# First products in the order in which their operands are made, V's low part on another engine, and a later turn of one unit's rows

## The diff under test

The first K product waits for each high part and each low part of x where it uses it, with the low part of x last in each channel part. The first Q product does all products with the high weight first. VectorE makes V's low weights, which GpSimd made. ScalarE makes V's high weights after it has copied K's result, and the second of the middle parts before it copies the direct keys. The direct queries go between the second and the last third of the V job. The second half's V transposes (`VT`) go to cycle 0 from cycle 6, and Q's jobs after it keep their cycles. The rows of unit 1 are turned inside cycle 2, after its first piece of scores, where they were turned at the end of cycle 1.

```diff
--- before.py
+++ after.py
@@ -118,7 +118,7 @@
               (("Q", 0, 2), 9), (("K", 1, 0), 11), (("V", 1, 0), 14)]
     JOBS = [job for job, _ in PLAN_A]
     NJOB_A = len(JOBS)
-    LATER = [("Q", 0, 3), ("Q", 1, 0), ("VT", 1, 0), ("Q", 1, 1), ("WE", 0, 0), ("Q", 1, 2), ("WE", 0, 1),
+    LATER = [("VT", 1, 0), ("Q", 0, 3), ("Q", 1, 0), ("Q", 1, 1), ("WE", 0, 0), ("Q", 1, 2), ("WE", 0, 1),
              ("Q", 1, 3), ("WE", 0, 2), ("WE", 0, 3)]
     JOBS += LATER
     JOB = {job: n for n, job in enumerate(JOBS)}
@@ -143,7 +143,7 @@
 
 
     STEPS = [(kind, b, 0) for b in range(TB) for kind in ("T1a", "T1b", "T2", "WO", "T3", "FF")]
-    FILL = dict(zip((2, 5, 6, 8, 10, 11, 13, 14, 16, 19), LATER))
+    FILL = dict(zip((0, 2, 5, 8, 10, 11, 13, 14, 16, 19), LATER))
     for n, job in enumerate(STEPS):
         b, k = divmod(n, 6)
         at = ((0, 2, 5, 7, 10, 13) if b < TB - 1 else (0, 1, 3, 6, 9, 11))[k]
@@ -616,9 +616,6 @@
             pool.wait_ge(sel_ready, 12)
             constant(nc.gpsimd.memset(KS[ROWS:NROW, :, :].rearrange("p g t -> p (g t)").bitcast(F32), ONE_ONE), 5)
             constant(nc.gpsimd.memset(VX[:, :, :, HD:2 * HD], 1.0), 6)
-            pool.wait_ge(wv_high, 1)
-            nc.gpsimd.tensor_tensor(WQ[:, 1, :, D + KD:D + 2 * KD], wv_raw,
-                                    WQ[:, 0, :, D + KD:D + 2 * KD].bitcast(F32), ALU.subtract).then_inc(wv_split, 1)
             wq_low(1)
             wq_low(2)
             wq_low(3)
@@ -819,14 +816,14 @@
             for c in range(NC):
                 x_high_half(0, c)
             wq_high_half(0)
+            act_job(JOB["K", 0, 0])
             act.wait_ge(wv_in, 16)
             nc.scalar.activation(WQ[:, 0, :, D + KD:D + 2 * KD], wv_raw, ACT.Copy).then_inc(wv_high, 1)
-            act_job(JOB["K", 0, 0])
             middle_part(0)
             wq_high_half(1)
             act_job(JOB["Q", 0, 0])
+            direct_keys()
             middle_part(1)
-            direct_keys()
             wq_high_half(2)
             wq_high_half(3)
             for j in (0, 2):
@@ -855,6 +852,8 @@
                     act.wait_ge(scores, e + 1)
                     nc.scalar.activation(PB[:, cyc % NP_BUF, k, :], PS[:, score_bank(e), :], ACT.Exp, scale=SCALE)\
                         .then_inc(probs, 1)
+                    if k == 0 and cyc == rows_cycle(1) + 1:
+                        turn_rows(1)
                     kind, b, _ = FILL.get(cyc - 2, ("", 0, 0))
                     if k == 0 and kind == "WO":
                         first_norm(b)
@@ -871,7 +870,7 @@
                     context_high(b, MISC_BANK[job])
                 if kind == "T3":
                     x1_high(b, MISC_BANK[job])
-                if cyc in ROWS_AT:
+                if cyc in ROWS_AT and ROWS_AT[cyc] > 1:
                     turn_rows(ROWS_AT[cyc])
                 if cyc in WO_HIGH_AT:
                     wo_high_half(WO_HIGH_AT.index(cyc))
@@ -955,6 +954,11 @@
                     s = m % 2
                     nc.vector.tensor_tensor(rest[:, s, :], bank, parts[:, s, 0, :], ALU.subtract)\
                         .then_inc(job_freed, 1)
+                    if m == 0:
+                        dve.wait_ge(wv_high, 1)
+                        nc.vector.tensor_tensor(WQ[:, 1, :, D + KD:D + 2 * KD], wv_raw,
+                                                WQ[:, 0, :, D + KD:D + 2 * KD].bitcast(F32), ALU.subtract)\
+                            .then_inc(wv_split, 1)
                     if m < 2:
                         dve.wait_ge(rest_split, m + 1)
                         dve.wait_ge(*freed(JOBS[n]))
@@ -1180,13 +1184,14 @@
             def share(part, parts, count):
                 return range(count * part // parts, count * (part + 1) // parts)
 
-            def halves(bank, lhs, rhs, part, parts, ready=None):
-
-                terms = [(c, a, b) for c in range(NC) for a, b in ((0, 0), (0, 1), (1, 0))]
+            TERMS = [(c, a, b) for c in range(NC) for a, b in ((0, 0), (0, 1), (1, 0))]
+
+            def halves(bank, lhs, rhs, part, parts, terms=TERMS, ready={}):
+
                 for k in share(part, parts, len(terms)):
                     c, a, b = terms[k]
-                    if ready is not None and (a, b) == (0, 0):
-                        pe.wait_ge(*ready(c))
+                    for wait in ready.get((c, a, b), []):
+                        pe.wait_ge(*wait)
                     last = nc.tensor.matmul(bank, lhs(a, c), rhs(b, c), start=(k == 0), stop=(k == len(terms) - 1))
                 return last
 
@@ -1203,14 +1208,28 @@
                 if kind in ("K", "V", "Q"):
                     if part == 0:
 
-                        pe.wait_ge(*{"K": (wk_split, 1), "V": (wv_split, 1), "Q": (wq_split, c + 1)}[kind])
+                        if (kind, h) not in (("K", 0), ("Q", 0)) or c:
+                            pe.wait_ge(*{"K": (wk_split, 1), "V": (wv_split, 1), "Q": (wq_split, c + 1)}[kind])
                         if kind != "K":
                             for cc in range(NC):
                                 pe.wait_ge(*x_split(h, cc))
+
+                    terms, ready = TERMS, {}
+                    if (kind, h) == ("K", 0):
+                        terms = [(cc, a, b) for cc in range(NC) for a, b in ((0, 0), (1, 0), (0, 1))]
+                        for cc in range(NC):
+                            ready[cc, 0, 0] = [(x_high, cc + 1)] + ([(wk_high, 1)] if cc == 0 else [])
+                            ready[cc, 1, 0] = [(wk_split, 1)] if cc == 0 else []
+                            ready[cc, 0, 1] = [x_split(0, cc)]
+                    if (kind, h) == ("K", 1):
+                        for cc in range(NC):
+                            ready[cc, 0, 0] = [x_split(1, cc)]
+                    if (kind, h, c) == ("Q", 0, 0):
+                        terms = [(cc, 0, b) for cc in range(NC) for b in (0, 1)] + [(cc, 1, 0) for cc in range(NC)]
+                        ready = {(0, 0, 0): [(wq_high, 1)], (0, 1, 0): [(wq_split, 1)]}
                     col = {"K": D, "V": D + KD, "Q": c * P}[kind]
                     last = halves(bank, lambda a, cc: WQ[:, a, cc, col:col + P],
-                                  lambda a, cc: XT[:, a, cc, half], part, parts,
-                                  (lambda cc: x_split(h, cc)) if kind == "K" else None)
+                                  lambda a, cc: XT[:, a, cc, half], part, parts, terms, ready)
                 elif kind == "VT":
                     if part == 0:
                         pe.wait_ge(*freed(("V", h, 0)))
@@ -1276,12 +1295,12 @@
                     pe_job(n, part)
                     for k in chunks_of_job(n, part):
                         chunk_scores(k)
+                    if JOBS[n] == ("V", 0, 0) and part == 1:
+                        direct_queries()
                     if JOBS[n] == ("V", 1, 0) and part == 1:
                         direct_rows()
                 if JOBS[n] == ("Q", 0, 0):
                     direct_keys()
-                if JOBS[n] == ("V", 0, 0):
-                    direct_queries()
             pe.wait_ge(consts, 6)
             FIRST_BEHIND = {3 + n % RING: JOBS[n] for n in range(NJOB_A - RING, NJOB_A)}
 
@@ -1351,10 +1370,12 @@
                         chunk_scores(n)
                     if j < len(pieces(cyc)):
                         piece_scores(cyc, j)
+                    if cyc == rows_cycle(1) + 1 and j == 0:
+                        turn_maxima(1)
                     filler(cyc, j)
                 if cyc:
                     accumulate(cyc - 1)
-                if cyc in ROWS_AT:
+                if cyc in ROWS_AT and ROWS_AT[cyc] > 1:
                     turn_maxima(ROWS_AT[cyc])
             pe.wait_ge(max_read, len(CHUNKS))
             pe.wait_ge(probs, SCORE_BANKS[NCYC - 1])
```

## The computation

```python
q = x @ Wq                       # 32 heads of 16
k, v = split(x @ Wkv)            # 8 groups of 16, each for 4 heads
weights = softmax(causal(q @ k.T) / 4)
x = layernorm(x + (weights @ v) @ Wo + bo)
x = layernorm(x + x @ W.T + bias + lora(x))
```

## Where the time went without the edit

| | |
|---|---|
| median of 3 runs | 342.46 us (341.93 to 342.88) |
| the profiled execution, its own time | 342.48 us |
| its span | 340.8 us |
| TensorE products busy | 323.8 us (95%) |
| VectorE busy | 257.2 us (75%) |
| ScalarE busy | 220.6 us (65%) |
| GpSimd busy | 135.9 us (40%) |
| TensorE busy from 0 to 15 us | 10.77 us |
| TensorE busy from 35 to 52 us | 14.72 us |
| TensorE busy from 100 to 300 us | 197.50 us |

### One profiled run, no edit

The page is one execution under the profiler, slowest core; times in us unless marked ns, Lnnn a source line. Parts: engine busy times, 40 slices in busy tenths (PEclk is TensorE's granted clock), DMA queues, the critical chain, the costliest instruction groups (busy, mean ns, idle before and its releaser), DMA issues.

```text
span 340.8 us, 7329 instructions
## 1 busy us (share of the span) xinstructions
PE 323.8 (95%) x2532; PEld 172.3 (51%) x2532; DVE 257.2 (75%) x786; ACT 220.6 (65%) x418; POOL 135.9 (40%) x268
## 2 busy tenths in 40 slices
PE   6899879999999999999999999999999999999993
PEld 2666444555444444454454444544545545458882
DVE  3647968989878889988889889888887961037664
ACT  4645637746748887757758768478587686962431
POOL 8855324423627675546122113120141122321553
PEclk9999999999999999999999999999999999999999
DMA  7785594773143111020010100000000000000002
GB/s 212 265 162 147 144 185 131 217 231 114 48 156 112 48 51 46 2 50 1 3 46 34 41 11 2 1 33 1 3 0 3 32 1 3 2 25 6 2 31 92
DMA packets 15563, 22.96 MB, mean 67 GB/s; under 512 B 1972, under 2 KB 9480, under 8 KB 15528
## 3 DMA queue, kind: packets, MB, share of 16 engines
q1 hardware_dynamic: 15528, 22.51, 23.3%
HBM read 16.29 MB, written 6.03 MB: 65 GB/s over the span
## 4 chain that ended last, share of the span: by engine, by line
PE 78%; DVE 8%; issue 5%; ACT 4%; DMA 3%; POOL 1%; SPq 1%; POOLq 0%; DVEq 0%; ACTq 0%
PE PS L1190 19%; PE PS L1318 19%; PE PS L1128 17%; PE PS L1340 16%; DVE scrap L915 3%; PE PS L1244 2%; PE PS L1236 2%; ACT PB L856 2%; DVE MX L908 2%; DMA X<-in_L_attn_x_turned_dram 2%; DMA QS<-NMR 1%; PE PS L1223 1%; PE PS L1145 1%; PE PS L1137 1%; ACT NMR L743 1%
## 5 line engine op out<-in xcount | busy, mean ns | idle before, releaser
L856 ACT ACTIVATE PB<-PS 128x512 f32<-128x512 f32 x288 | 155.2, 601 | 55.5 <-PE PS L1340 54.3
L915 DVE CUSTOM_DVE_ANT_0 scrap<-PS,mask 128x128 bf16<-128x128 f32 (+3 forms) x256 | 111.6, 487 | 18.4 <-PE PS L1128 17.8
L1128 PE MATMUL PS<-KS,QS 96*128 96x512 bf16 (+3 forms) x384 | 108.0, 329 | 2.2 <-DVE MX L908 0.8
L1340 PE MATMUL PS<-QS,KS 99*128 99x512 bf16 x288 | 106.5, 382 | 1.0 <-ACT PB L856 0.6
L908 DVE TENSOR_REDUCE MX<-PS 128x1 f32<-128x512 f32 x128 | 82.0, 684 | 12.0 <-PE PS L1128 11.3
L696 POOL TENSOR_SCALAR_AFFINE_SELECT PB<-PB 128x256 f32<-128x256 f32 (+1 forms) x96 | 46.4, 486 | 106.1 <-ACT PB L856 103.0
L1318 PE MATMUL PS<-PB,VX 128*32 128x256 f32 (+1 forms) x1280 | 78.8, 364 | 0.6 <-ACT PB L856 0.3
L1128 PEld LDWEIGHTS PS<-KS,QS 96*128 96x128 bf16 x384 | 32.7, 97 | 50.9 <-issue 13.0
L1318 PEld LDWEIGHTS PS<-PB,VX 128*32 128x32 f32 x1280 | 33.5, 109 | 41.8 <-issue 18.9
L1190 PE MATMUL PS<-XT,WQ 128*128 128x512 f32 x144 | 44.0, 431 | 2.2 <-DVE XT L1036 1.8
L1340 PEld LDWEIGHTS PS<-QS,KS 99*128 99x128 bf16 x288 | 27.5, 98 | 31.1 <-ACT PB L856 8.4
(11 more groups left out here) (92 smaller groups left out, 268.4 us busy)
## 6 DMA issues: line engine op xcount, KB each, us to landing
scr_q<-parts SPq DMA_DIRECT2D x8, 384.0 KB, 4.0
QS<-scr_q SPq DMA_DIRECT2D x15, 192.0 KB, 3.0
X<-in_L_attn_x_turned_dram SPq DMA_DIRECT2D x8, 256.0 KB, 6.0
X<-in_L_attn_x_dram SPq DMA_DIRECT2D x8, 256.0 KB, 3.0
out_dram<-TC SPq DMA_DIRECT2D x8, 256.0 KB, 2.0
QS<-scr_q SPq DMA_DIRECT2D x15, 128.0 KB, 3.1
RAW<-in_L_attn_Wo_dram SPq DMA_DIRECT2D x2, 512.0 KB, 5.9
RAW<-in_L_ffn_W_dram SPq DMA_DIRECT2D x2, 512.0 KB, 8.9
```

The lines of the kernel that those rows point to most:

```text
L856: nc.scalar.activation(PB[:, cyc % NP_BUF, k, :], PS[:, score_bank(e), :], ACT.Exp, scale=SCALE)\
L915: last = nc.vector.tensor_tensor_reduce(out=scrap[:, n % 2, (j - j0) * width:(j - j0 + 1) * width], in0=bank[:, j - j0, :], in1=mask[:, HT ...
L1128: last = nc.tensor.matmul(PS[:, CHUNK_BANK[n], k * width:(k + 1) * width], QS[0:ROWS, u % SLOTS, j, qb * P:(qb + 1) * P], KS[0:ROWS, g, k0 ...
L1340: nc.tensor.matmul(PS[:, score_bank(e), :], KS[0:NROW, u % G, kb * P:(kb + 1) * P], QS[0:NROW, u % SLOTS, heads[0]:heads[-1] + 1, s * HQ + ...
```

## A guess before measuring

TensorE was taken to bound the kernel nearly everywhere the change acts, waiting long only twice from 8.91 us on. Terms: 1.6 - 0.3 + 1.1 - 0.3 = 2.1 us, so 342.5 - 2.1 = 340.4 us, range 339.2 to 341.9.

## Timing with the edit

The edit hardly moved the run time (-0.45%).

| | before | changed |
|---|---|---|
| median, 15 executions of each | 342.58 us (341.22 to 343.73) | 340.99 us (340.53 to 342.00) |
| ratio | | 0.9955, 95% interval 0.9940 to 0.9969 |
| profiled execution, its own time | 342.48 us | 340.83 us |
| its span | 340.8 us | 339.1 us |

The kernel became faster by 0.45%, 1.54 us of 342.58, with an interval of 1.1 to 2.1 us.

A forecast was written before the change was run, and what follows sets the result against it.

The forecast's parts named there:

- First keys: Last six products of K, from 8.91 us: taking x's high parts first ends K about 0.6 us earlier.
- the wait ahead of them: TensorE's 1.23 us idle before the turned keys: their low part ends near 12.9, not 14.5; 1.6 us, K's 0.6 included.
- Direct queries: Placed after two thirds of V, they arrive before their parts: 0.3 us is given back.
- Unit 1's rows: TensorE's 1.80 us idle before turning the second unit's rows: work placed first should hide about 1.1 us.
- the early gain: Way to the other side: VectorE, busy 14.2 of the 17 us to 52, keeps it from passing; 343.2 us, slower 0.06.
- rows that come too late: Second unit's rows, turned half a microsecond later in the cycle, may be missed by about 0.3 us.
- What follows is continuous TensorE work, so it should reach the end: After the second unit's rows: the whole 2.1 us gain should last to the kernel's end, 342.5 to 340.4 us.

The follow-up runs named there:

- the second part alone: The kernel before with only the V transposes in cycle 0 and unit 1's rows turned after the first piece of cycle 2: 342.39 us, ratio 0.9990.

## Looking back

### Why the prediction was right, and where it wasn't

**The main cause** of the gain is the first 16 us: K's products end 0.5 us earlier, and VectorE's low part of the keys, which TensorE waits for, takes 0.69 us instead of 1.78, because GpSimd no longer works beside it on a low part of its own. With the first products alone (order of terms, V's low part on VectorE, direct queries inside V) and everything later as before, the kernel was 1.3 us faster (ratio 0.9962, 0.9942 to 0.9982); with the moved transposes and the later turn alone 0.3 us (0.9990, 0.9972 to 1.0009), which can't be told from nothing; with both 1.54 us.

**First keys and the wait ahead of them: right.** The prediction had K's products end 0.6 us earlier and the keys' low part end at 12.9 us instead of 14.5, 1.6 us together. In the one pair of traces the low part ended at 12.64 us, and the turned keys started at 12.69 instead of 14.54, 1.85 us earlier. But x landed 0.25 us earlier in the changed kernel's trace. What was gained is seen from the end of ScalarE's copy of the fourth and last part of x (us, and in the last three columns us behind that end):

| kernel | copy ends | K's result read | keys start | first chunks |
|---|---|---|---|---|
| before | 8.78 | 1.83 | 5.76 | 12.83 |
| before, with the moved transposes and the later turn | 9.39 | 1.82 | 5.06 | 12.14 |
| changed | 8.53 | 1.32 | 4.16 | 11.52 |
| changed, transposes and turn as before | 8.72 | 1.35 | 4.19 | 11.44 |
| changed, other bank for the third product with W | 10.09 | 1.32 | 4.16 | 11.41 |
| changed, turn put back | 9.53 | 1.31 | 4.15 | 11.40 |
| changed, V's low part on GpSimd | 9.06 | 1.32 | 4.16 | 11.70 |

The eighth trace, with the order of the terms put back, is left out, as its clock rose late. So the new order of K's terms gave 0.5 us, and the keys came 1.6 us earlier than in the one trace of the old start, 0.9 us earlier than in the other; of this 1.3 to 1.4 and 0.6 to 0.7 us were left at the first chunks. The reason was right too: VectorE's low part took 1.78 us because GpSimd was making V's low part from 12.67 on, and takes 0.69 now. Both instructions read two tensors in SBUF; where VectorE came first, it kept its 0.69 us and GpSimd's took 1.75 instead of 1.28. The Trainium skill, SBUF — State Buffer, section "SBUF: two separate sides", says that such a pair shares one pair of ports under an exclusive lock that is held for the whole instruction; by that the second starts when the first ends, and the trace agrees: VectorE's ended 0.54 us behind GpSimd's, and where it was first, GpSimd's ended 1.13 us behind VectorE's.

What the prediction didn't say is that this made a floor. GpSimd takes up V's low part when it has filled its constants: it began at 12.54 to 12.67 us in all three traces in which it makes it, though x landed up to 0.6 us apart. In the second trace of the old start x landed 0.6 us later than in the first, and the keys still started at 14.45 us: VectorE's low part began at 13.31, later within GpSimd's, and took 1.08 us. In the kernels with V's low part on VectorE the start of the keys follows x. So an early x gains more from the change than a late one.

**The split between the two steps** isn't settled. With V's low part alone put back the ratio was 0.9974, with the order of the terms alone put back 0.9985, against 0.9955: 0.65 and about 1.0 us. Against the median of the kernel with only the turn put back, on the same chip, they are 1.0 and 0.6 us, the other way round. The steps also overlap. In the trace with V's low part on GpSimd the keys were on time, because K's earlier end let VectorE begin 0.07 us ahead of GpSimd, and the first chunks lost only 0.2 to 0.3 us. The prediction had no term for Q, whose products now start with the high weights; the run that put the old order back did so for K and Q together and can't part the two. The traced execution of that run had a late rise of the clock. ScalarE's new order was in all variants of the start and wasn't tested by itself; in the trace of the kernel before it wasn't in the way, as ScalarE had made V's high weights by 10.43 us and then waited 0.18 us for K's products.

**Direct queries: right.** 0.3 us were to be given back; TensorE waited 0.20 us there, and of the 1.85 us between the two traces 1.56 were left at the first chunks.

**Unit 1's rows: the step that failed.** The prediction let the new place hide 1.1 us of a wait of 1.80 us. The wait became 0.42 and 0.68 us, with 0.6 us of moved transposes ahead of it, and the lead after it was 1.56 us as before it. What ends the wait isn't TensorE's to move: in the changed kernel VectorE is at work from the first maximum at 20.5 us to the last one of unit 1 at 41.3, with four waits of 2.6 us in all, GpSimd splits them until 42.6, and only then can they be turned. In all eight traces the turn came 22.7 us behind the first chunks (22.69 to 22.71), whatever work TensorE had in between; that is also why the early gain did pass to it. And the Q product behind the turned rows takes their bank and so waits for ScalarE's copy wherever the turn stands: with the turn put back to the end of cycle 1, turn to Q product took 1.05 us, against 1.06 in the changed kernel and 1.06 in the kernel before. The 0.3 us for rows that come too late was oversized: unit 1's scores started at 49.50 us, 0.05 us behind the rows' landing, and the lead fell from 1.56 to 1.46.

**What came in its place.** The transposes gave 0.53 us, not at the turn but in cycle 6 that they left; in each of the five variants that have them in cycle 0 it is 0.50 to 0.52 us. A further 0.43 us stand in this pair of traces because the kernel before had waited there for unit 3's rows. All six variants show 0.44 to 0.46 us at this place, the one with the first products alone too, so this part belongs to the traced execution of the kernel before and not to the change.

**"What follows is continuous TensorE work, so it should reach the end": wrong by 0.84 us.** From 120 to 257 us it held to 0.03 us. Then the third product with W met a bank that had just been filled and waited 0.6 us for VectorE. The time from unit 14's turn to unit 15's was 24.03 to 24.06 us in the changed kernel and in the four variants that have the moved transposes and the same late bank, and 23.22 us in the two kernels without the move. With the product in another bank it was 23.69 us, and the kernel was no faster in the median (341.14 us).

**The sum.** Predicted 2.1 us, measured 1.54 (interval 1.1 to 2.1). 1.3 of the 2.1 were for the start, and the first products alone measured 1.3, with an interval of 0.6 to 2.0; 0.8 was for the second part, and that alone measured 0.3. The start's mechanism was right; that its size agrees to the tenth is in part luck, as the executions without a fall of the clock alone give 0.8 us. The second part's mechanism was another, and that the total came out near is luck there.

**What the second part does.** It takes away the falls of the clock. In one trace, of the kernel with the first products alone, the granted clock fell to 0.50 after the single wait of 1.79 us. The other executions show only their mean granted clock: 33 of 57 of the kernel before had 0.992 or less (medians 343.4 to 343.6 us against 342.0 to 342.1), and 5 of 12 of the one with the first products alone. With the transposes in cycle 0 it was 1 of 72 (the changed kernel, the second part alone, and the four variants on the changed kernel), and one more had 0.993 and took 343.07 us. What this is worth is set against the 0.84 us lost near the end, so that the second part alone nets 0.3 us. That it is the length of the wait, and not something else in cycles 0 to 2, was argued, not isolated; that the late turn isn't needed was shown: with the turn put back none of 12 was below 0.995.

### What to carry to other kernels

Where an instruction with two SBUF inputs takes longer than its twin, look at what the other of VectorE and GpSimd began just before: moving that work into idle time of the one that is waited for, or only letting the waited-for instruction start first, can take the whole stretch away (1.78 us to 0.69 here). A later place for a job gains nothing while its inputs set its time and its bank holds up the next job; read both ends of the wait, and how far its end lies behind the event that started the chain (22.7 us in eight of eight traces here). And where a program places buffers by rotation, compare the whole placement after moving one job: here a move to cycle 0 cost 0.84 us at cycle 65, of which another bank for one product returned 0.37.

### What the runs showed of the hardware

- In the trace of the kernel with the first products alone a wait of TensorE of 1.79 us was followed by a fall of the granted clock to 0.50, from 44.3 us on, for 3.4 us; in that of the kernel before a wait of 1.80 us was not. The fall cost the one trace 1.57 us of lead; the two groups of the kernel before, told apart by their mean clock, differ by 1.5 us (342.06 and 343.56), those of the other kernel by 0.85 (341.26 and 342.11). In the traces with waits of 1.18 us, or of 0.42 and 0.68 us with work between, the clock didn't fall. A profile of one execution can miss this; the mean clocks of many executions can point to it. The Trainium skill, TensorE: Matmul & The Clock Gate, section "What's actually happening", says that the gate follows how busy TensorE has been recently; the trace agrees with the direction.
- At the start of the kernel the clock row of the page says nothing before its first record, which lay between 4.1 and 7.2 us in seven executions and at 13.0 us in one. Weight loads tell it: 188 ns behind that record, and 287 to 338 ns ahead of it in the late one. That execution took 343.74 us, where the median of the nine shorter ones of its kernel was 341.74.
- x, sent as four transfers of 256 KB, landed differently from execution to execution: the copy of its third part started between 6.80 and 8.42 us in eight traces. In the five traces with the changed kernel's order of terms the keys started 4.15 to 4.19 us behind the end of the copy of the fourth part, so its landing sets when the work there starts.
